# A graph layer on TensorE: packed offsets, and edge weights applied to the rows

### What is the reference?

```python
for l in range(N_LAYERS):
    f1 = relu(x[row] @ nb_W[l] + nb_b[l])
    f2 = relu(x[col] @ self_W[l] + self_b[l])
    h = relu(concatenate([f1, f2], axis=1) @ att1_W[l] + att1_b[l])
    log_alpha = (h @ att2_W[l] + att2_b[l])[:, 0]
    mask = clip(sigmoid(log_alpha) * (ZETA - GAMMA) + GAMMA, 0.0, 1.0)
    rowsum = segment_sum(mask, row, num_segments=n) + 1e-06
    d_inv_sqrt = clip(rowsum ** (-0.5), 0.0, 10.0)
    vals = mask * d_inv_sqrt[row] * d_inv_sqrt[col]
    x = segment_sum(vals[:, None] * x[col], row, num_segments=n)
    out = out + x
return layernorm(x_in + out)
```

### What was edited?

The eight offsets of a group are packed into one 32-bit word, three bits each, when the edges are set up. TensorE loads four words once in a round, and takes each offset out by a shift and a mask in registers. The one-hots of the three kept groups become plain (one compare for eight tiles), and ScalarE multiplies the weights into the rows `k_x`, in place; TensorE waits for the rows by halves of four tiles.

```diff
-        spot_of = sb("spot_of", [1, TILES + 2 * U], mybir.dt.int16)
+        spot_of = sb("spot_of", [1, TILES], I32)
+        spots_of = sb("spots_of", [1, GROUPS + 4], I32)
...
-            spot = [[pe.alloc_register(f"pe_spot{h}_{k}") for k in range(2 * U)] for h in range(2)]
+            spot = [pe.alloc_register(f"pe_spot{j}") for j in range(4)]
...
-                def spots(h, at):
-
-                    pe.load(spot[h], spot_of[0:1, ds(at, 2 * U)])
-
-                def sum_edges(to, j, hot, rows):
-                    at = [pe.snap(r, min_val=0, max_val=(U - 1) * HID)
-                          for r in spot[j // 2][j % 2 * U:(j % 2 + 1) * U]]
+                def spots(b):
+                    pe.load(spot, spots_of[0:1, ds(b * 4, 4)])
+
+                def sum_edges(to, j, hot, rows, ready, half):
+                    of = pe.snap(spot[j], min_val=0, max_val=(1 << 3 * U) - 1)
+                    to_left = HID.bit_length() - 1
                     for k in range(U):
-                        last = plus(to[:, ds(at[k], HID)], hot[:, k, :], rows[:, k, 0:HID])
+                        bits = of >> (3 * k - to_left) if 3 * k > to_left else of << (to_left - 3 * k) if 3 * k < to_left else of
+                        at = pe.snap(bits & ((U - 1) * HID), min_val=0, max_val=(U - 1) * HID)
+                        if k % (U // 2) == 0:
+                            pe.wait_ge(ready, half + (k // (U // 2) + 1))
+                        last = plus(to[:, ds(at, HID)], hot[:, k, :], rows[:, k, 0:HID])
                     return last
...
-                        pe.wait_ge(k_xin[i], (l * QUADS + (b + 1)) * 16)
-                        sum_edges(bank[i], i, k_hot[i], k_x[i]).then_inc(k_o[i], 1)
-                        if i == 0:
-                            spots(1, (b * 4 + 2) * U)
+                        sum_edges(bank[i], i, k_hot[i], k_x[i], k_xs, (l * K_STEPS + k) * 2).then_inc(k_o[i], 1)
                         if i == 2:
-                            spots(0, (b * 4 + 4) * U)
+                            spots(b + 1)
...
+                        act.wait_ge(k_xin[i % 3], (l * QUADS + (b * 2 + (i // 3 + 1))) * 16)
+                        act.wait_ge(k_wt, l * (K_STEPS + 1) + b * 6 + (i + 1))
+                        scale_rows(k_x[i % 3], k_x[i % 3], lambda k: k_weight[i % 2][:, 1, k:k + 1], k_xs)
...
-                def weigh(i, k, at):
-
-                    j = i % 2
-                    v.tensor_copy(rows_now[j][:, :], row_lo[:, ds(at, U)]).then_inc(k_wt, 1)
+                def weigh(j, k, at):
                     dve.wait_ge(k_sel, l * (2 * (K_STEPS + 1)) + k * 2 + 2)
                     v.tensor_tensor(k_weight[j][:, 1, :], k_weight[j][:, 0, :], mask[:, ds(at, U)],
                                     ALU.mult).then_inc(k_wt, 1)
-                    dve.wait_ge(k_wt, l * (2 * (K_STEPS + 1)) + k * 2 + 2)
-                    for e in range(U):
-                        last = v.tensor_scalar(k_hot[i % 3][:, e, :], iota_b[:, :], rows_now[j][:, e:e + 1],
-                                               k_weight[j][:, 1, e:e + 1], ALU.is_equal, ALU.mult)
-                    last.then_inc(k_w, 1)
...
                         look_up(i + 1, k + 1, next_at)
-                        weigh(i + 1, k + 1, next_at)
+                        build_onehot(k_hot[(i + 1) % 3], row_lo[:, ds(next_at, U)]).then_inc(k_w, 1)
                         join_last(b, i)
+                        weigh((i + 1) % 2, k + 1, next_at)
```

More of the change, by code:

```diff
@@ L276, in build @@
         k_onehot = [sem("k_onehot_dve"), sem("k_onehot_act")]
-        k_rows, k_sel, k_wt, k_w, g_xs, k_acc = (
-            sem("k_rows"), sem("k_sel"), sem("k_wt"), sem("k_w"), sem("g_xs"),
+        k_rows, k_sel, k_wt, k_w, k_xs, g_xs, k_acc = (
+            sem("k_rows"), sem("k_sel"), sem("k_wt"), sem("k_w"), sem("k_xs"), sem("g_xs"),
             [sem(f"k_acc{c}") for c in range(3)])
@@ L590, in _ @@
                 clear(bank[2]).then_inc(k_o[2], 1)
-                spots(0, 0)
+                spots(0)
                 with pe.Fori(0, QUADS) as b:
@@ L611, in _ @@
                             pe.wait_ge(g_w, m + 1)
-                            pe.wait_ge(g_xs, (m + 1) * 2)
-                            sum_edges(bank[3], 3, g_hot, g_x).then_inc(g_o, 1)
+                            sum_edges(bank[3], 3, g_hot, g_x, g_xs, m * 2).then_inc(g_o, 1)
                         stay_busy(2)
@@ L855, in _ @@
             link(v.tensor_tensor(spots, by_step, by_step[:, :, 0:1].to_broadcast(steps_wide), ALU.subtract))
-            v.memset(spot_of[0:1, TILES:TILES + 2 * U], 0)
-            v.tensor_scalar(spot_of[0:1, 0:TILES], spot_of[0:1, 0:TILES], float(HID), None, ALU.mult).then_inc(s_edges, 1)
+            v.memset(spots_of[0:1, GROUPS:GROUPS + 4], 0)
+            packed = spots_of[0:1, 0:GROUPS].unsqueeze(2)
+            link(v.tensor_copy(packed, spots[:, :, U - 1:U]))
+            for k in reversed(range(U - 1)):
+                last = v.scalar_tensor_tensor(out=packed, in0=packed, scalar=8.0, in1=spots[:, :, k:k + 1],
+                                              op0=ALU.mult, op1=ALU.add)
+                if k:
+                    link(last)
+            last.then_inc(s_edges, 1)
             dve.wait_ge(s_edges, 1)
@@ L992, in _ @@
                 look_up(0, 0, 0)
+                weigh(0, 0, 0)
                 for j in range(3):
                     dve.wait_ge(a_kept[j], (l + 1) * (16 * QUADS))
-                weigh(0, 0, 0)
+                build_onehot(k_hot[0], row_lo[:, 0:U]).then_inc(k_w, 1)
                 dve.wait_ge(l_end, l * 3 + 2)
```

### What did one profiled run look like?

One profiled execution on the slowest core, in us unless ns is written; L12 is line 12 of the kernel. 1 busy time (PEld: TensorE's weight loads), 2 busy tenths in 40 slices (PEclk: granted clock), 3 DMA queues, 4 the chain that ended last, 5 costly groups with the idle time before them and its releaser, 6 DMA issues.

```text
span 10635.1 us, 199487 instructions
## 1 busy us (share of the span) xinstructions
PE 6472.0 (61%) x45495; PEld 5622.2 (53%) x45814; DVE 7981.6 (75%) x33420; ACT 2043.5 (19%) x4175; POOL 6098.0 (57%) x6324
## 2 busy tenths in 40 slices
PE   3155555555588875555555568886555555558886
PEld 1145455555466665554554456665555555546665
DVE  8867777777688876777777678886777777768888
ACT  0021111111133331111111123333111111113332
POOL 0037777777533426777777733333777777753332
PEclk6565555555588885555555578887555555558887
DMA  0022223222533332222232443333222222253333
GB/s 20 0 55 72 72 71 71 72 71 71 80 90 90 90 83 68 71 72 71 72 71 70 67 94 90 92 88 71 72 72 71 72 71 72 71 81 90 90 90 75
DMA packets 921875, 778.06 MB, mean 73 GB/s; under 512 B 697300, under 2 KB 700660, under 8 KB 921460
## 3 DMA queue, kind: packets, MB, share of 16 engines
q0 software_dynamic: 199680, 368.45, 16.9%
q1 hardware_dynamic: 722164, 409.31, 14.1%
HBM read 620.19 MB, written 157.08 MB: 73 GB/s over the span
## 4 chain that ended last, share of the span: by engine, by line
PE 35%; POOL 23%; issue 21%; DVE 12%; DMA 6%; ACT 1%; ACTq 0%; DVEq 0%; POOLq 0%; SPq 0%
PE bank L459 12%; POOL k_hot L433 10%; POOL got L433 9%; PE bank L564 7%; PE bank L569 7%; PE bank L532 5%; DMA got<-qx_table,index 4%; POOL g_hot L433 4%; DVE acc L794 2%; DVE acc L795 2%; PE bank L522 1%; DVE hidden L906 1%; DVE hidden L904 1%; DVE small L909 1%; DMA k_hot<-qx_table,index 1%
## 5 line engine op out<-in xcount | busy, mean ns | idle before, releaser
L532 PE MATMUL bank<-p_all,onehot_t 128*128 x10032 | 2301.0, 424 | 1628.4 <-issue 1618.9
L532 PEld LDWEIGHTS bank<-p_all,onehot_t 128*128 128x128 f32 x10032 | 2186.3, 330 | 1679.4 <-issue 1679.4
L433 POOL DMA_INDIRECT got<-qx_table,index x2496 | 2395.1, 960 | 798.7 <-issue 762.4
L446 POOL DMA_INDIRECT got<-y_table,index x1248 | 1250.0, 1002 | 1967.8 <-ACT index L702 1456.9
L459 PE MATMUL bank<-mask,onehots 128*128 128x3 bf16 x4992 | 677.2, 184 | 1273.9 <-DVE mask L922 1273.8
L433 POOL DMA_INDIRECT k_hot<-qx_table,index x1248 | 1201.3, 963 | 380.4 <-issue 366.4
L433 POOL DMA_INDIRECT g_hot<-qx_table,index x1248 | 1200.9, 962 | 380.4 <-issue 377.6
L459 PEld LDWEIGHTS bank<-mask,onehots 128*128 128x128 bf16 x4992 | 519.3, 104 | 1544.9 <-issue 1436.8
L958 DVE SCALAR_TENSOR_TENSOR p_all<-iota_b,col_hi,bank 128x104 f32<-128x104 bf16 x3768 | 953.9, 317 | 442.7 <-PE bank L564 438.6
L564 PE MATMUL bank<-d,onehot_t 128*128 128x104 bf16 x11376 | 797.4, 243 | 621.5 <-issue 552.0
L654 ACT ACTIVATE small<-small 128x8 f32<-128x8 f32 x624 | 130.2, 209 | 5123.7 <-DVE small L911 5123.7
(11 more groups left out here) (158 smaller groups left out, 9641.4 us busy)
## 6 DMA issues: line engine op xcount, KB each, us to landing
p_all<-col_rows SPq DMA_DIRECT2D x474, 256.0 KB, 3.5
kept_x<-got SPq DMA_DIRECT2D x312, 256.0 KB
k_x<-kept_x SPq DMA_DIRECT2D x312, 256.0 KB, 3.5
got<-qx_table,index POOLq DMA_INDIRECT x2496
kept_x<-g_hot SPq DMA_DIRECT2D x156, 256.0 KB
p_all<-kept_x SPq DMA_DIRECT2D x156, 256.0 KB
g_hot<-qx_table,index POOLq DMA_INDIRECT x1248
k_hot<-qx_table,index POOLq DMA_INDIRECT x1248
```

The source lines that it names most:

```text
L433: pool.indirect_dma_start(got[j][:, k, :], None, qx_table, bass.IndirectOffsetOnAxis(ap=index[j][:, k:k + 1], axis=0)).then_inc(a_got[j], 16)
L446: pool.indirect_dma_start(got[j][:, k, 0:HID], None, y_table, bass.IndirectOffsetOnAxis(ap=index[j][:, k:k + 1], axis=0)).then_inc(g_got[j ...
L532: last = mm(bank_p[h][:, k, :], onehot_t[h][:, k, :], p_all[:, ds(ids[k], 1), :].rearrange("p o d -> p (o d)"), start=True, stop=True)
```

### How fast was the old version?

| what | value |
|---|---|
| median of 3 runs | 10635.88 us (10630.31 to 10636.82) |
| the profiled execution, its span | 10636.9 us, 10635.1 us |
| mean granted clock of TensorE | 0.622 |
| busy: PE, DVE, ACT, POOL | 61%, 75%, 19%, 57% |
| chain that ended last: PE, POOL, issue, DVE | 35%, 23%, 21%, 12% |

### What was expected?

TensorE alone, its matmuls and issue waits, was taken to bound a layer's second phase: 1.9 + 0.5 - 0.6 = 1.8, with a little for the second gap 2.0 us, in 156 rounds 310 us: 10320 us, 8 in 10 between 10060 and 10610.

### Faster or slower?

Run time went down by 7.3%.

The change takes the kernel from 10635.47 us to 9860.9 us (medians of 4 runs each): ratio 0.9273, 95% interval 0.9257 to 0.9289, 775 us less, where 310 were forecast.

The account below looks back on a forecast made before the run.

Parts of the forecast that it names:

- the remaining gap: TensorE's second issue gap per 32 tiles, behind a load of offsets: counted as it is; one gap going gives 1.9 us.
- The clock: TensorE's clock should sag less with fewer gaps, judged by line 564's matmuls: 0.5 us of 32 tiles.
- VectorE as slack: VectorE swaps 24 compares of about 0.28 us for three of 1.2, saving some 3 us, off the chain.
- ScalarE's weights in good time: ScalarE takes three groups of 2.0 us, to about 13 us of 32 tiles; weights come several us before their matmuls.
- The register operations: Two on TensorE for nearly every tile, mostly hidden: 20 ns a tile charged, 0.6 us for 32 tiles.
- The forecast's way to the slower side: TensorE's register operations not hidden, 60 ns each: 64 take 3.8 us, kernel about 10930 us; slower given 0.18.

### Why was the prediction wrong?

The direction was right and the size was not: 310 us were forecast, 775 came, and the time lies under the range.

And most of the gain needs VectorE's relief as well: the packed offsets alone took 10447 us, the weights moved to ScalarE alone 10654 us, beside 10656 us for the kernel before.

**The step that failed: the remaining gap was counted as staying.** The prediction said that no row told whether four words load sooner than sixteen, and took 1.9 us of a round for one gap, with a little for the second. (The round, read as 20.0 us from a count of compares, was 20.43.) Both went, and TensorE's idle time of a round fell by 3.4 us. By the prediction's own sum a second gap was worth 1.9 us in 156 rounds, about 300 us; that would have made the forecast about 10020 us, still 160 above what was measured. The rest is the clock.

**The clock was sized too small, and this was the larger miss.** 0.5 us of a round was counted for it. `pick_rows`, the matmuls that look the factor of `col` up, alone fell from 5.09 to 3.80 us of a round and the clearing matmuls from 5.11 to 3.88, together 2.5 us. The rows to see it were there: the prediction set 24 matmuls of `pick_rows` at 1.62 us in the mean and 1.10 at their best, which is about 1.6 us of a round for the three sets in it, and counted a third of that. In us 3100 to 3700 of the kernel before, all 30 sets of 24 that had no gap in front took 1.26 us; of the 59 right behind a gap 14 took 1.27, and the others up to 2.26. In one that took 2.26 us, behind a gap of 1.90, the granted clock was 0.50, the lower level of 1.2 GHz. With the gaps gone no slow ones are left. The Trainium skill, "TensorE: Matmul & The Clock Gate", Part 1, says that the throttled rate is the default and that activity releases it; the trace agrees: in the kernel with one load of sixteen words `pick_rows` took 2.16 us right behind the gap, at a granted clock of 0.54, and 1.26 us a group later, at 1.00.

**VectorE as slack: right for the kernel before, and not the whole of it.** The weights moved to ScalarE alone, which cut VectorE's busy time from 336 to 270 of 400 us, gained nothing, so VectorE was off the path. But it was not far off: with the offsets packed alone a round fell only to 19.13 us, and TensorE waited for VectorE for 37.4 of 400 us. The second part of the change, one-hots without weights on VectorE and the weights on ScalarE, was worth nothing by itself, and about 566 us (10447 less the change's 9881 beside it) once the gaps were gone.

**ScalarE's weights in good time: wrong, at a small price.** Several microseconds of lead were forecast. In a round of the change's trace the scaling of the three kept groups ended 0.4 us before, 0.4 us after and 0.05 us before the first matmul of its group. In the chain after, ScalarE has a quarter of phase B, more than half of it in the one-hots for `pick_rows`, which wait behind the scaling; without the scaling of the three groups the kernel took 9745 us, 133 us less than the change.

**The register operations: 0.6 us of a round was charged for them.** `sum_edges`, the matmuls that add the edges up, grew by 1.06 us. With the offsets fixed, and so no shifts and masks, the kernel took 9672 us, 206 us or 1.3 us of a round less. But with these operations kept and ScalarE's scaling left out the four groups took 7.8 us of a round as well, against 8.71 in the change, so the price is that of the two together, in a round so short that ScalarE's rows come late. The forecast's way to the slower side, 60 ns for each of 64 operations, did not come: that would be 3.8 us.

### What carries over to other kernels?

Time the loads of registers in front of matmuls: here one of sixteen words stopped TensorE for 1.1 to 1.8 us in the mean, and one of four for at most 0.42. Pack what can be unpacked by shifts, and price a load by its words, from two sizes if there are any. Where a gap of idle TensorE goes, take the clock's share from the slow copies of the same matmuls in the trace, not as a rest. And before work off the path is called slack, ask what limit comes next when the first one goes: here two parts worth 208 and 1 us were worth 775 together.

### What did the runs show of the hardware?

A load of sixteen words into TensorE's registers left 1.77 us without a matmul in the mean (two a round, 16-bit words) or 1.1 us (one a round, 32-bit words); one of four 32-bit words at most 0.42, and none where the shifts and masks were left out. So the bytes alone do not order the gaps: the 64 bytes of sixteen 32-bit words left a shorter one than the 32 bytes of sixteen 16-bit words. The Trainium skill, "Perfetto Trace Analysis", Sequencer Loop, has it that an engine's instructions are pushed into a queue while control instructions are executed in the sequencer's microcode. That a load of registers is one of these, and holds the queue's supply up, fits the gaps but is not shown, and what part of a gap is a fixed one no run here shows.

A gap of 1.1 us cost more than itself: with it a round was 1.54 us longer, 0.70 of them in TensorE's idle time and 0.83 in its busy time. Of the busy time `pick_rows` alone took 0.86 us more and the clearing matmuls about 0.8, and `sum_edges` took 0.85 less, in a round in which ScalarE's rows came in time.
